# An audio tower on one core: expert values computed once and spread by transfers, shared experts regrouped, softmax sums moved, a new order of work

**Profile.** One profiled execution on the slowest core, in us unless ns is written; L12 is line 12 of the kernel. 1 busy time (PEld: TensorE's weight loads), 2 busy tenths in 40 slices (PEclk: granted clock), 3 DMA queues, 4 the chain that ended last, 5 costly groups with the idle time before them and its releaser, 6 DMA issues.

```text
span 1376.8 us, 25395 instructions
## 1 busy us (share of the span) xinstructions
PE 1107.1 (80%) x7779; PEld 889.6 (65%) x7779; DVE 907.6 (66%) x5887; ACT 674.9 (49%) x1678; POOL 718.8 (52%) x927
## 2 busy tenths in 40 slices
PE   3666678787878997899798959997988989987982
PEld 2333445564457776777676748876876779877982
DVE  1238975997589777967797588858874599622011
ACT  1233223552435475657554447655743676565651
POOL 1035133602466556056677772347686786567743
PEclk8556557685868898999897979998979999999996
DMA  4500000000002424142324442234145556576882
GB/s 110 171 0 12 1 1 1 12 2 1 1 5 72 126 91 128 54 138 79 102 76 130 131 110 82 88 101 125 58 130 176 159 162 195 174 211 204 253 258 77
DMA packets 96657, 137.94 MB, mean 100 GB/s; under 512 B 9286, under 2 KB 71177, under 8 KB 96521
## 3 DMA queue, kind: packets, MB, share of 16 engines
q0 software_dynamic: 30336, 100.85, 23.4%
q1 hardware_dynamic: 66184, 35.47, 9.3%
HBM read 112.76 MB, written 23.53 MB: 99 GB/s over the span
## 4 chain that ended last, share of the span: by engine, by line
DVE 34%; PE 31%; POOL 11%; DMA 8%; ACT 8%; issue 7%; SPq 1%; POOLq 0%; DVEq 0%; ACTq 0%
PE bank L573 27%; PE bank L577 4%; POOL gbuf L1138 4%; DMA xin<-in_x_dram 3%; DVE idx L1600 3%; DVE sc L1606 3%; DVE hot L1668 3%; DVE hot L1675 3%; POOL wbuf L1162 2%; DVE idx L1618 2%; DVE top L1612 2%; ACT hid L1392 2%; DVE otile L1797 2%; DVE cand L1639 2%; DVE cand L1630 1%
## 5 line engine op out<-in xcount | busy, mean ns | idle before, releaser
L1392 ACT ACTIVATE hid<-bank,wbuf 128x128 f32<-128x128 f32 x672 | 193.0, 381 | 38.6 <-PE bank L573 38.4
L573 PE MATMUL bank<-xTs,wbuf 128*128 128x128 f32 x1344 | 195.5, 292 | 19.7 <-DMA wbuf<-in_c_experts_dram,wrow 13.6
L1162 POOL DMA_INDIRECT wbuf<-in_c_experts_dram,wrow x168 | 165.9, 988 | 67.1 <-issue 32.7
L573 PEld LDWEIGHTS bank<-xTs,wbuf 128*128 128x128 f32 x1344 | 179.4, 205 | 31.0 <-ACT hid L1392 19.8
L573 PE MATMUL bank<-wbuf,hid 128*128 128x128 f32 x1344 | 187.8, 285 | 9.2 <-ACT ybuf L1404 7.0
L573 PEld LDWEIGHTS bank<-wbuf,hid 128*128 128x128 f32 x1344 | 172.7, 200 | 19.6 <-issue 9.7
L1138 POOL DMA_INDIRECT gbuf<-ys_dram,slot x96 | 97.1, 1012 | 55.6 <-issue 43.2
L1152 POOL DMA_INDIRECT xs_dram<-xtok,slot x96 | 95.8, 998 | 38.0 <-issue 27.9
L1797 DVE SCALAR_TENSOR_TENSOR otile<-gbuf,wk,otile 128x128 f32<-128x128 f32 (+1 forms) x96 | 30.4, 371 | 108.5 <-DMA gbuf<-ys_dram,slot 107.6
L1538 DVE BATCH_NORM_STATS2 bn<-bank 128x6 f32<-128x128 f32 (+1 forms) x96 | 22.1, 285 | 93.5 <-PE bank L577 93.5
L573 PE MATMUL bank<-hot 96*128 96x64 f16 x1472 | 64.5, 217 | 22.1 <-DVE hot L1675 22.1
(11 more groups left out here) (264 smaller groups left out, 2691.1 us busy)
## 6 DMA issues: line engine op xcount, KB each, us to landing
xbuf<-xs_dram SPq DMA_DIRECT2D x39, 256.0 KB
ys_dram<-ybuf SPq DMA_DIRECT2D x39, 256.0 KB, 2.8
xs_dram<-gbuf SPq DMA_DIRECT2D x2, 2432.0 KB, 16.0
xin<-in_x_dram SPq DMA_DIRECT2D x8, 372.0 KB
wbuf<-in_c_experts_dram,wrow POOLq DMA_INDIRECT x168, 4.7
xs_dram<-xtok,slot POOLq DMA_INDIRECT x96
gbuf<-ys_dram,slot POOLq DMA_INDIRECT x96
w<-in_L_ffn_se_w_dram SPq DMA_DIRECT2D x2, 512.0 KB
```

Source lines behind the costliest of these rows:

```text
L573: return pe.matmul(o, lhsT, rhs, start=start, stop=stop)
L1162: pool.indirect_dma_start(wbuf[:, r % RING, :], None, a["c_experts"], bass.IndirectOffsetOnAxis(wrow[:, bl % 2, t:t + 1], 0)).then_inc(w_i ...
L1392: ins = ae.activation(hid[:, k % 3, f, 0:n], UP[k % 2][:, 128 * f:128 * f + n], ACT.Gelu, bias=bias)
```

**Timings so far.**

- median of 3 runs: 1386.29 us
- profiled execution: 1378.82 us, span 1376.8 us
- PE / weight loads busy: 1107.1 us (80%) / 889.6 us (65%)
- DVE busy: 907.6 us (66%)
- ACT busy: 674.9 us (49%)
- POOL busy: 718.8 us (52%)
- chain that ended last: DVE 34%, PE 31%, POOL 11%, DMA 8%, ACT 8%, issue 7%
- transfers: 137.94 MB, mean 100 GB/s

**Reference program.**

```python
h = tok(x)                                   # patches of 16 frames x 32, stride 8, @ W.T + b
h = h + L0_attn(layernorm(h))                # two gated layers, relu scores, softmax, two gates
h = h + L0_ffn(layernorm(h))                 # product keys, below
h = h + L1_attn(layernorm(h))                # one head of attention
h = h + L1_ffn(layernorm(h))                 # 16 routed experts (top 4) + 2 shared, below

# L0_ffn: 8 heads, top 16 of 64 keys on each side, top 16 of the 256 sums
ci = ix0[..., :, None] + ix1[..., None, :]   # an index below 127: only 128 experts are ever used
fi = take_along_axis(ci, pos, -1)
w = softmax(fs)
inner = einsum('bsd,bshkd->bshk', hidden, expert_down[fi])
out = einsum('bshk,bshko->bso', gelu(inner) * w, expert_up[fi])

# L1_ffn
shared = (mlp(x, se_w1[0], ...) + mlp(x, se_w1[1], ...)) / 2      # 128 -> 512 -> 128, exact gelu
routed = sum over e of combine[:, e] * mlp(x, re_w1[e], ...)
```

**Change tried.** Expert values (`expert_input`): before, the down weights were loaded in eight copies (`dnT[:, q, :]` holds expert 8p + q in the columns 8p to 8p + 7), and eight matmuls and eight GELUs of 368 columns filled `act[:, q, :]`. After, one matmul and one GELU give `peers` (128 experts x 368 tokens); SyncE stores it to DRAM (`keep_peers`) and reads it back with 16 transfers, each one eight-expert row of 11.8 KB broadcast to eight partitions (`spread_peers`). Shared experts: before 6 items of a token piece and an expert, with four up matmuls, four GELUs of at most 128 columns and four down matmuls each; after 8 items of an expert and a quarter of its hidden units, with one up matmul and one GELU of 368 columns and three down matmuls. Softmax: the sums of exponentials come from the accumulator of ScalarE's activation, one call for each of the four sequences, and in the last attention the subtraction of the maximum is that activation's bias. All ticks and paces are new.

```diff
-X_IN = 10
+X_IN = 1
-SHARED_AT = 91
-ROUTED_AT = 210
-S_PACE = 13
-R_PACE = [21, 21, 12, 14, 9]
-GELU_LAG = 10
-DOWN_LAG = 24
-EVAC_LAG = 7
+SHARED_AT = 104
+ROUTED_AT = 219
+S_PACE = 10
+R_PACE = [21, 21, 12, 13, 8]
+GELU_LAG = 1
+DOWN_LAG = 21
+EVAC_LAG = 1
-FETCH_LAG = 44
+FETCH_LAG = 101
 PE_AT = dict(
-    patch0=-13, patch1=-3, product=3, ln_in_a0=9, ln_back_a0=65, gated00=84, gated01=95, gated10=114, gated11=124,
+    patch0=32, patch1=33, product=37, ln_in_a0=45, ln_back_a0=86, gated00=87, gated01=110, gated10=130, gated11=139,
...
+SP_AT = dict(
+    keep_peers=373, spread_peers=397)
...
-            new, pace = [("S", g, s, j) for s in range(NSUB) for j in range(SH)], S_PACE
+            new, pace = [("S", g, j, f) for j in range(SH) for f in range(FC)], S_PACE
...
+            def keep_peers(g):
+
+                sp.wait_ge(in_act, g + 1)
+                after(sp, act_in, 16 * P16 * g)
+                sp.dma_start(peers_dram[:, :], peers[:, :]).then_inc(peer_kept, 16)
+
+            def spread_peers(g):
+
+                sp.wait_ge(peer_kept, 16 * g + 16)
+                after(sp, up_mm, g)
+                v = peers_dram.rearrange("(p q) n -> p (q n)", q=Q8)
+                for p in range(P16):
+                    sp.dma_start(act[8 * p:8 * p + 8, :, :].rearrange("t q n -> t (q n)"),
+                                 v[p:p + 1, :].broadcast_to([8, Q8 * N])).then_inc(act_in, 16)
...
-            def expert_input(g, q):
+            def expert_input(g):
...
-                after(pe, in_act, Q8 * g + q)
-                mm(B1[:, 0:N], dnT[:, q, :], hnT[:, :]).then_inc(in_mm, 1)
+                mm(B1[:, 0:N], dnT[:, :], hnT[:, :]).then_inc(in_mm, 1)
...
-                    for f in range(FC):
-                        ins = mm(UP[k % 2][:, 128 * f:128 * f + n], w1[:, j, 128 * f:128 * f + 128], xd[:, o:o + n])
+                    ins = mm(UP[k % 2][:, 0:N], w1[:, j, 128 * f:128 * f + 128], xd[:, :])
...
-                    for f in range(FC):
-                        ins = mm(y, hid[:, k % 3, f, 0:n], w2[:, j, f, :], start=False,
-                                 stop=(t == NSUB - 1 and j == SH - 1 and f == FC - 1))
+                    for s, (o, n) in enumerate(SUBS):
+                        ins = mm(DN[0][0:n, 128 * s:128 * s + 128], h[:, o:o + n], w2[:, j, f, :], start=False,
+                                 stop=(s == NSUB - 1 and j == SH - 1 and f == FC - 1))
...
             def mask_inputs(g, half):
 
                 q0, q1 = 4 * half, 4 * half + 4
-                pool.wait_ge(in_act, Q8 * g + q1)
+                pool.wait_ge(act_in, 16 * P16 * (g + 1))
...
             def exps(st, g):
                 ae.wait_ge(sc_shift[st], g + 1)
-                ae.activation(prob[st][:, :], prob[st][:, :], ACT.Exp).then_inc(sc_exp[st], 1)
+                for b in range(GB):
+                    p, total = prob[st][:, L * b:L * b + L], asum[st][:, b:b + 1]
+                    if st == A:
+                        ins = ae.activation(p, p, ACT.Exp, accum_out=total)
+                    else:
+                        ins = ae.activation(p, B2[0:L, L * b:L * b + L], ACT.Exp, bias=amax[B][:, b:b + 1], accum_out=total)
+                ins.then_inc(sc_exp[st], 1)
...
-            def expert_input(g, q):
-                ae.wait_ge(in_mm, Q8 * g + q + 1)
-                if q == 0:
-                    after(ae, up_mm, g)
-                ae.activation(act[:, q, :], B1[:, 0:N], ACT.Gelu).then_inc(in_act, 1)
+            def expert_input(g):
+                ae.wait_ge(in_mm, g + 1)
+                after(ae, peer_kept, 16 * g)
+                ae.activation(peers[:, :], B1[:, 0:N], ACT.Gelu).then_inc(in_act, 1)
```

More of the change, by code:

```diff
@@ L70 @@
 S = 496
-X_IN = 10
[L72 to L75, removed]
-SHARED_AT = 91
-ROUTED_AT = 210
-S_PACE = 13
-R_PACE = [21, 21, 12, 14, 9]
-GELU_LAG = 10
-DOWN_LAG = 24
-EVAC_LAG = 7
[L83 to L87, removed]
-FETCH_LAG = 44
-FETCH_PACE = 10
-ADD_LAG = 10
-PE_AT = dict(
-    patch0=-13, patch1=-3, product=3, ln_in_a0=9, ln_back_a0=65, gated00=84, gated01=95, gated10=114, gated11=124,
[L93 to L99, removed]
@@ L100 @@
-ACT_AT = dict(
[L101 to L110, removed]
@@ L111 @@
-DVE_AT = dict(
[L112 to L119, removed]
@@ L120 @@
-POOL_AT = dict(
-    ln_a0=54, probs_a=195, ln_a1=291, query_norm0=326, half_norms0=385, query_norm1=397, mask0=412, candidates0=433,
-    query_norm2=454, half_norms1=466, half_norms2=492, mask1=505, weights0=522, candidates1=526, weights1=619,
-    candidates2=708, weights2=759, ln_b0=874, probs_b=949, ln_b1=988)
+X_IN = 1
+SETUP_PE = 286
+SETUP_ACT = 265
+SETUP_DVE = 301
+HALVE = 810
+SHARED_AT = 104
[5 more added lines that the diff above has]
+EVAC_LAG = 1
@@ new lines @@
+TURN_LEAD = 23
+X_LEAD = 21
+W_LEAD = 10
+SCATTER_START = 134
+SCATTER_PACE = 2
+FETCH_LAG = 101
+FETCH_PACE = 9
+ADD_LAG = 3
+PE_AT = dict(
+    patch0=32, patch1=33, product=37, ln_in_a0=45, ln_back_a0=86, gated00=87, gated01=110, gated10=130, gated11=139,
+    score_row=163, values_a=164, scores_a=173, turn_probs_a=204, att_a=207, gate0=221, gate1=240, ln_in_a1=261,
+    ln_back_a1=303, queries0=309, turn_queries0=337, squares0=339, keys00=345, keys01=354, inputs0=356,
+    queries1=359, turn_queries1=397, squares1=415, keys10=419, keys11=423, queries2=443, turn_queries2=492,
+    squares2=496, keys20=509, keys21=528, cells0=550, slots0=565, sums0=623, cells1=650, slots1=681, sums1=725,
+    cells2=756, slots2=769, sums2=816, up=834, ln_in_b0=845, ln_back_b0=872, project0=890, project1=914,
+    scores_b=915, values_b=932, turn_probs_b=955, att_b=974, ln_in_b1=978, ln_back_b1=997, logits=1003, count=1034,
+    ranks=1037, pick=1060, turn_comb=1078)
@@ new lines @@
+ACT_AT = dict(
+    pieces0=14, pieces1=15, embedded=38, norm_a0=65, normed_a0=71, gated00=99, gated01=122, gated10=130,
+    gated11=139, score_row=155, score_inputs=158, values_a=161, exps_a=176, prob_turned_a=190, attended=205,
+    gate0=230, gate1=238, norm_a1=283, normed_a1=292, query_squares0=301, turned_queries0=327, half_squares0=339,
+    key_scores00=346, key_scores01=352, query_squares1=363, inputs0=374, turned_queries1=398, half_squares1=401,
+    key_scores10=412, key_scores11=426, key_indices0=429, query_squares2=438, turned_queries2=487,
+    half_squares2=491, cell_exps0=498, key_scores20=503, key_scores21=520, key_indices1=539, cell_exps1=540,
+    cells_turned0=552, cells_turned1=663, key_indices2=689, cell_exps2=713, cells_turned2=757, add_experts=832,
+    norm_b0=860, normed_b0=873, projected0=890, projected1=906, exps_b=929, values_b=931, prob_turned_b=959,
+    add_attended=978, norm_b1=986, normed_b1=988, gate_exps0=999, gate_exps1=1019, comb_turned=1102)
@@ new lines @@
+DVE_AT = dict(
+    stats_a0=54, gated0=111, gated1=168, shift_a=212, sum_a=231, combine=266, stats_a1=276, query_sum0=321,
+    query_scale0=355, first_keys0=371, query_sum1=372, first_indices0=373, query_scale1=375, drop_keys0=417,
+    next_keys0=419, next_indices0=420, first_keys1=438, first_indices1=450, query_sum2=457, drop_keys1=483,
+    query_scale2=486, first_pairs0=487, next_pairs0=510, next_keys1=511, weigh0=527, next_indices1=537,
+    first_pairs1=556, next_pairs1=560, hot0=570, weigh1=620, first_keys2=638, own_blocks0=657, first_indices2=678,
+    drop_keys2=683, next_keys2=701, next_indices2=721, hot1=732, first_pairs2=741, next_pairs2=752, weigh2=756,
+    own_blocks1=757, hot2=796, own_blocks2=827, stats_b0=864, shift_b=930, sum_b=934, stats_b1=984,
+    shift_logits=1021, gate_probs=1025, picks=1026, tile_counts=1038, gates=1040, places=1051, weight_rows=1058,
+    pair_weights=1498)
@@ L126, in due @@
+POOL_AT = dict(
+    ln_a0=89, probs_a=216, ln_a1=304, query_norm0=329, query_norm1=409, half_norms0=410, half_norms1=450,
+    candidates0=475, query_norm2=505, mask0=509, mask1=519, half_norms2=545, weights0=566, candidates1=581,
+    weights1=655, candidates2=730, weights2=759, ln_b0=893, probs_b=974, ln_b1=1009)
+SP_AT = dict(
+    keep_peers=373, spread_peers=397)
 def due(at, tick):
@@ L208 @@
 SETUP_PE_AT, SETUP_ACT_AT, SETUP_DVE_AT, HALVE_AT = {SETUP_PE: 0}, {SETUP_ACT: 0}, {SETUP_DVE: 0}, {HALVE: 0}
-FIRST = min(min(t.values()) for t in (PE_AT, ACT_AT, DVE_AT, POOL_AT))
+FIRST = min(min(t.values()) for t in (PE_AT, ACT_AT, DVE_AT, POOL_AT, SP_AT))
 assert len(SCATTER_AT) == len(FETCH_AT) == G * XDMAS and len(ADD_AT) == G
@@ L229, in build @@
         ys_dram = [nc.dram_tensor(f"ys_dram{i}", [NTM * TS, D], F32, kind="Internal").ap() for i in range(2)]
+        peers_dram = nc.dram_tensor("peers_dram", [128, N], F32, kind="Internal").ap()
         ident = sb("ident", [128, 128])
@@ L258, in build @@
         merge16 = sb("merge16", [2 * NC, 2, 4 * SLOTS], F16)
-        dnT = sb("dnT", [128, Q8, 128])
+        dnT = sb("dnT", [128, 128])
+        peers = sb("peers", [128, N])
         upR = sb("upR", [128, Q8, 128])
@@ L308, in build @@
```

(75 more changed lines are left out.)

**Outcome.** Slower: a run takes 3.1% more time than it did.

The changed kernel took 1430.61 us (median of 4 runs, 1425.28 to 1447.01) against 1387.82 us for the kernel before, measured beside it: a ratio of 1.031, 95% interval 1.021 to 1.040. It is slower by 3%.

What follows compares the result with a forecast made beforehand. TensorE was taken to bound the kernel from the second group to the last but one. At most 56 + 5 + 34 = 95 us leave it, about half reaching the end: 1334 us, range 1290 to 1372.

Steps and rivals of the forecast that it cites:

- TensorE bounds the kernel from the second group to the last but one: Second to last-but-one group of sequences: TensorE busy nine tenths or more of most slices, VectorE close behind.
- Seven eighths of the expert values' matmuls leave TensorE, 56 us: Expert values: one matmul per group in place of eight, which cost 64.0 us in all, takes 56 us off TensorE.
- The shared experts' matmuls lose 5 us: Shared experts' first matmuls: same columns, 368 at a time in place of 128, weight loads overlapping; 5 us off TensorE.
- ScalarE loses perhaps 45 us: ScalarE loses seven eighths of its expert values and about half its shared-expert evictions, perhaps 45 us; this shortens only waits.
- The wait for frames goes, 34 us: Patch transposes' four waits for the load of their frames, 34.3 us in all, should go through the new order.
- The spread, 1.5 MB of transfers a group, costs nothing: New transfers, some 1.5 MB per group, stand over 100 ticks ahead of the masking that needs them; no cost was counted.
- The rival: SyncE's queue: store and spread wait, delaying tile loads and stores 5 us a group or more; about 1400 us, no own chance.

**Why the prediction was wrong.**

It forecast 1334 us (range 1290 to 1372) and a gain; the kernel took 1430.61 us against 1387.82 us, a ratio of 1.031. The main cause is the form of the spread, the transfers that bring a group's expert values back from DRAM to all partitions: sixteen transfers of one row to eight partitions each, 1.5 MB a group, which kept only 47% of the DMA engines' time in use and lasted 24 us, and held back the gathers of expert weights and the loads of routed tiles that TensorE needed next. With the same bytes in eight transfers of sixteen partitions, and nothing else changed, the kernel took 1365.10 us against 1379.60 us for the kernel before, measured beside it (ratio 0.989). With the expert values computed by eight matmuls again, and no spread, it took 1354.56 us (0.983). The prediction's steps, one by one:

- **TensorE bounds the kernel from the second group to the last but one, being busy for nine tenths or more of most slices.** This was misread. Of the page's 40 slices 14 show a 9; of the 25 in the middle, from the ninth on, 11 do and 13 show a 7 or an 8. The chain that ended last ran over VectorE for 34% and over TensorE for 31%.
- **Seven eighths of the expert values' matmuls leave TensorE, 56 us.** Right as a count of that group, which fell from 64.0 to 6.9 us, and far too large as time given back. With only the single matmul, the store and the spread put into the kernel before, TensorE's busy time fell by 12.0 us, from 1107.1 to 1095.1 us. Two things took the rest. The records of these matmuls overlap their neighbours', so that only 47.6 of the 64.0 us were theirs alone, and 7.4 us of that remain for the one matmul that is left. And the other matmuls, the same in both kernels, took 28.2 us longer, at a granted clock of 0.813 over the span in place of 0.838. That the lower clock is the whole reason for the 28.2 us is likely and was not tested. In the order of the changed kernel the same comparison, one matmul with a spread of eight transfers against eight matmuls, gives 15.4 us (1074.7 and 1090.1 us, granted clock 0.838 and 0.860).
- **The shared experts' matmuls lose 5 us.** Too large for the up matmuls that were meant, which took 52.0 us in place of 36.6 + 16.9 = 53.5 us, and the down matmuls, no part of the sum, rose from 37.9 + 17.4 = 55.3 us to 41.1 + 24.9 = 66.0 us.
- **ScalarE loses perhaps 45 us.** Its busy time fell by 37.5 us, from 674.9 to 637.4 us.
- **The wait for frames goes, 34 us.** Right. It fell from 34.3 to 2.4 us, and the new order is what did it: with the single matmul and the spread alone in the old order it was still 27.0 us.
- **The spread, 1.5 MB of transfers a group, costs nothing because it stands over 100 ticks ahead of the masking that needs it.** This is the step that failed. Its own reader was hardly held up: GpSimd waited 12.4 us in all for it. The price was paid by others. The longest weight gather went from 9.4 to 25.7 us from issue to landing, one tile load took 30.1 us, and TensorE's waits for the two rose from 19.7 to 109.2 us. Without the spread, in the same order, they were 30.8 us, so 78.4 us of them are the spread's. The prediction priced the spread by its bytes and its own deadline and never asked how long it holds the DMA engines, nor what else is in flight then.
- **The rival: the two new steps wait in SyncE's queue for ScalarE and for their own transfer, hold back tile loads by some 5 us a group or more, and the time is about 1400 us.** The right direction and the right victims in part, the wrong mechanism, and too small. SyncE stood 370.1 us in all for ScalarE's values before the store, but with the spread in eight transfers it stood longer, 392.1 us, and that kernel took 1365.10 us. The issue of sixteen transfers did take 5.5 us, but the tile load behind them landed 24 us after its own issue, and the gathers, which do not pass through SyncE's queue at all, were late as well. With 8 transfers the issue was hardly shorter (in the third group 4.9 us in place of 5.4), and most of the loss was gone.

The Trainium skill, in "DMA: Bandwidth & Descriptors", section "Why a DMA increments its semaphore by 16 and not by 1", says how many DMA engines a transfer issued from SyncE uses: the largest number up to 16 that divides the slowest dimension longer than one of both sides. A transfer of one row broadcast to 8 partitions is confined to 8 engines by that rule, one of 16 rows to 16 partitions uses all 16. The trace agrees: in the third group's spread 8 packets were under way at once for 88% of the time in the first form, and 14 to 16 for 78% of it in the second; the mean share of the engines' time was 0.47 and 0.85. That is a factor of two at most, and the packets were done in 22.3 us in the first form and in 7.0 us in the second. The rest is that each packet of 11.8 KB took longer in the first, 1.42 us against 0.80 us (medians). The two forms differ in the partitions that are written at once too, eight neighbours or sixteen with a step of eight, and no run here separates this from the number of engines. Which engines they are, no view here shows.

That the new order makes the waits, through the smaller lead of the gathers, was tried and is false for most of them. With the lead put back from 10 to 28 ticks the changed kernel took 1463.18 us against 1379.60 us: the wait for weights fell to 5.1 us and the wait for tiles rose to 110.6 us. And with only the single matmul, the store and the spread put into the old kernel it took 1429.89 us (ratio 1.036), with 70.2 us of waiting for weights. What the new order does add is some 15 us of waiting for tiles: 20.9 us with eight matmuls and no spread, against 6.1 us before.

Even the better spread did not pay: the kernel with it took 11 us more than the one with eight matmuls (1361.68 to 1370.59 us against 1350.11 to 1356.88 us). TensorE was busy 15.4 us less in it, but waited more: 53.0 us for tiles and weights against 30.8 us, and 24.8 us for VectorE's queries against 11.3 us. The matmuls that were taken away had in part filled time in which TensorE now waits.

What stays open: how the 1.7% of the rest of the change divides between the new order, the shared experts and the softmax sums; why a packet of the first form takes longer; and whether another place for a spread over all engines could make it pay.

**What to carry to other kernels.**

A transfer has two prices: its latency to its own reader, and the time for which it holds DMA engines that others need. Before compute is traded for transfers, divide their bytes by the rate that their shape reaches, and look at what else is issued in that stretch. Cut a broadcast so that one transfer writes many partitions and reads as many rows: here sixteen of each in place of eight and one, for the same bytes, gave back 4.2 of the 4.8 points that the trade had cost. Matmuls taken off an engine that also waits give back less than their busy time: here 12 to 15 us for 55. And where one wait is cured by a greater lead, look at once for the wait that takes its place.

**What the runs showed of the hardware.**

The same 1.5 MB from DRAM to 128 partitions, in rows of 11.8 KB, took 24 us as 16 transfers to 8 partitions each (47 to 94 GB/s in 2 us stretches) and some 9 us as 8 transfers to 16 partitions each (up to 283 GB/s). The first form kept 8 packets of 1.42 us under way, the second 14 to 16 of 0.80 us. The first, though it left half of the engines' time unused, delayed another queue's transfers more than the second: the slowest gather took 25.7 us beside the first form, 12.9 us beside the second and 7.5 us with no spread. TensorE's matmuls after a wait of 11 us ran at half pace, 2.05 us for eight records in place of 1.06 us, at a granted clock of 0.58 in those 6 us. Over whole kernels the granted clock was lower in every run where the matmuls had been taken away: 0.813 to 0.820 against 0.833 to 0.844 in the old order, 0.837 to 0.840 against 0.859 to 0.861 in the new one.
